# Cross-attention on one core: the loops of all five engines over the batches are written out

**Profiler page.** One profiled execution on the slowest core, in us unless ns is written; L12 is line 12 of the kernel. 1 busy time (PEld: TensorE's weight loads), 2 busy tenths in 40 slices (PEclk: granted clock), 3 DMA queues, 4 the chain that ended last, 5 costly groups with the idle time before them and its releaser, 6 DMA issues.

```text
span 1414.9 us, 27146 instructions
## 1 busy us (share of the span) xinstructions
PE 1346.5 (95%) x10566; PEld 1080.4 (76%) x10566; DVE 800.5 (57%) x1736; ACT 667.9 (47%) x1163; POOL 378.9 (27%) x278
## 2 busy tenths in 40 slices
PE   7999989999899999999999889988999999999998
PEld 4979879797797978889644446853468789999996
DVE  3674656746566467754747654574854334444445
ACT  4373542735436364452615643432244446666663
POOL 3412213131130312215033036730026730000021
PEclk9999999999999999999999989999999999999999
DMA  6212112111120212201320321102075369999993
GB/s 236 76 31 62 45 62 75 47 61 31 63 89 32 64 43 79 72 16 61 142 104 1 123 120 60 60 8 112 0 285 87 120 219 356 369 360 356 359 372 126
DMA packets 35984, 176.30 MB, mean 125 GB/s; under 512 B 8929, under 2 KB 9105, under 8 KB 27554
## 3 DMA queue, kind: packets, MB, share of 16 engines
q1 hardware_dynamic: 32930, 166.59, 33.0%
q0 software_dynamic: 2944, 8.17, 1.6%
HBM read 160.55 MB, written 14.20 MB: 124 GB/s over the span
## 4 chain that ended last, share of the span: by engine, by line
PE 39%; DVE 4%; POOL 3%; ACT 3%; issue 2%; DMA 0%; POOLq 0%; ACTq 0%; DVEq 0%
PE ps L1656 20%; PE ps L1689 16%; ACT arena L830 1%; POOL arena L686 1%; PE ps L1664 1%; DVE dU_lo L1613 1%; PE ps L2129 1%; POOL slot_rows L663 0%; PE ps L1779 0%; POOL u_lo L623 0%; POOL x L600 0%; DVE amax L1294 0%; DVE arena L1288 0%; DVE stats L1077 0%; ACT xnT L703 0%
## 5 line engine op out<-in xcount | busy, mean ns | idle before, releaser
L538 POOL TENSOR_TENSOR c_lo<-xn,c_hi 128x1024 fp32r<-128x1024 f32 x64 | 157.1, 2458 | 486.3 <-ACT c_hi L733 486.3
L1656 PE MATMUL ps<-arena 128*128 128x128 f32 (+4 forms) x1680 | 214.5, 299 | 4.8 <-DVE arena L1288 2.7
L1656 PEld LDWEIGHTS ps<-arena 128*128 128x128 f32 (+3 forms) x1680 | 175.4, 179 | 37.7 <-issue 24.2
L1689 PE MATMUL ps<-wv_hi,c_hi 128*128 128x256 f32 x512 | 149.6, 292 | 6.6 <-issue 6.6
L1689 PE MATMUL ps<-wv_lo,c_hi 128*128 128x256 f32 x512 | 146.3, 286 | 0.0
L1689 PE MATMUL ps<-wv_hi,c_lo 128*128 128x256 f32 x512 | 146.2, 286 | 0.0
L1779 PE MATMUL ps<-ident,arena 128*128 128x128 f32 x1024 | 136.2, 279 | 7.8 <-DVE arena L1154 6.1
L1170 DVE CUSTOM_DVE_ANT_0 arena<-ps,arena,mx 128x512 f32<-128x512 f32 x192 | 135.4, 747 | 7.0 <-issue 7.0
L1779 PEld LDWEIGHTS ps<-ident,arena 128*128 128x128 f32 x1024 | 109.8, 141 | 36.4 <-DVE arena L1154 13.4
L1613 DVE TENSOR_TENSOR dU_lo<-arena,dU_hi 128x1024 fp32r<-128x1024 f32 x76 | 88.0, 1220 | 83.7 <-ACT dU_hi L1026 83.7
L750 ACT ACTIVATE arena<-arena,negm 128x2048 f32<-128x2048 f32 x64 | 127.9, 1999 | 11.9 <-DVE negm L1180 11.9
(11 more groups left out here) (291 smaller groups left out, 2635.8 us busy)
## 6 DMA issues: line engine op xcount, KB each, us to landing
arena<-in_m SPq DMA_DIRECT2D x42, 2048.0 KB, 7.9
xn<-in_ctx SPq DMA_DIRECT2D x64, 512.0 KB, 3.5
arena<-in_w SPq DMA_DIRECT2D x8, 1024.0 KB, 7.1
y_rows<-arena SPq DMA_DIRECT2D x1, 7680.0 KB, 36.8
arena<-in_mask SPq DMA_DIRECT2D x4, 1024.0 KB, 4.9
y_rows<-arena SPq DMA_DIRECT2D x16, 256.0 KB, 7.5
arena<-in_wqkv SPq DMA_DIRECT2D x1, 3072.0 KB, 12.9
arena<-in_wm SPq DMA_DIRECT2D x1, 2048.0 KB, 7.3
```

The costliest lines, as they stand in the source:

```text
L538: nc.gpsimd.tensor_tensor(c_lo[:, n % 2, :, :], cx[n % 2], c_hi[:, n % 2, :, :].bitcast(F32), ALU.subtract)\
L1656: return nc.tensor.matmul(out, lhsT, rhs, start=(k == 0), stop=(k == n - 1))
L1689: ins = nc.tensor.matmul(out, x_(k), y_(k), start=start and k == 0 and i == 0, stop=stop and k == chunks - 1 and i == 2)
```

**Timings so far.**

| | before |
|---|---|
| median of 3 runs | 1414.82 us (1413.09 to 1416.41) |
| the profiled execution, its own time | 1416.65 us |
| its span in the trace | 1414.9 us |
| TensorE matmuls busy | 1346.5 us (95%) |
| VectorE busy | 800.5 us (57%) |
| ScalarE busy | 667.9 us (47%) |
| GpSimd busy | 378.9 us (27%) |
| instruction queues of the DMA, q8 and q14 | 1.28 MB and 0.26 MB |
| instructions recorded | 27146 |

**Task.**

```python
B, S, D, L, H, DH = 4, 128, 512, 2048, 16, 32
q = split_heads(layernorm(x) @ W_q.T + b_q)          # (B, H, 128, 32)
k = split_heads(ctx @ W_k.T + b_k)                   # (B, H, 2048, 32)
v = split_heads(ctx @ W_v.T + b_v)
s = where(mask == 0, -inf, q @ k^T * DH**-0.5)
o = merge_heads(softmax(s) @ v)
x = x + o @ W_o.T + b_o
# ... self-attention, experts, mixing, gated linear attention, experts
```

**Modification.** Each of the five `Fori` loops over batches becomes a Python loop, so that the bodies stand one behind the other with the batch number as a constant. The order of the work within each engine stays as it is.

```diff
@@ sync
-            with sp.Fori(0, B - 1) as b:
+            for b in range(B - 1):
                 for n in range(2, NH + 2):
                     load_ctx(b, n)
@@ gpsimd
-            with pool.Fori(0, B) as b:
+            for b in range(B):
                 for n in range(NH):
@@ scalar
-            with act.Fori(0, B - 1) as b:
+            for b in range(B - 1):
                 batch(b, False)
             batch(B - 1, True)
@@ vector
-            with dve.Fori(0, B - 1) as b:
+            for b in range(B - 1):
                 batch(b, False)
             batch(B - 1, True)
@@ tensor
-            with pe.Fori(0, B - 1) as b:
+            for b in range(B - 1):
                 batch(b, False)
             batch(B - 1, True)
```

**Estimate beforehand.** TensorE was taken to bound cross-attention; 12.3 us for jumps plus 3.5 us for VectorE waits made 15.9 us, and 1414.8 - 15.9 = 1398.9 us. It predicted 1399.2 us, range 1396 to 1404.

**Effect.** The edit saved 0.82% of the run time.

The kernel after takes 1404.17 us (median of 6, 1403.18 to 1406.6) against 1415.66 us for the one before (median of 6). The ratio is 0.9918 with a 95% interval of 0.9901 to 0.9934, so about 11.5 us faster. The forecast was 1399.2 us, in a range of 1396 to 1404.

A forecast was written before the change was run, and what follows sets the result against it.

The forecast's parts named there:

- 12.3 us in the two halves that begin with a jump back of TensorE: Cross-attention, first halves of 88.29 and 89.95 us against 82.95 in batch 3: both excesses, 5.34 + 7.00 us, should go.
- 3.5 us in four halves without one: Cross-attention, first half of batch 0 and second halves of batches 0 to 2: about 0.88 us each, estimated to be won.
- the 82.95 us that the batch already written out had shown: First half of batch 3 in cross-attention, entered without a jump, 630.36 - 547.41 us: the measure for halves without loops.
- the 0.88 us by which a half without a jump is longer in the loop: Cross-attention halves of 83.84 and 83.83 us against 82.95: put down to waits on loop-register values, on VectorE above all.
- the whole excess at the boundaries: Cross-attention, first halves after a jump: gaps of 2.74 and 3.82 us, the rest mostly matmuls at a lower granted clock.
- what comes after cross-attention ... should move forward as a whole: Everything behind cross-attention awaits its output or freed buffers, so the full 15.9 us should come off the 1414.8 us.

**Why the prediction was right in cross-attention and wrong in the time.**

**The mechanism in cross-attention was right, and its size in the trace.** The forecast was that writing the loops out takes 15.9 us from cross-attention: 12.3 us in the two halves that begin with a jump back of TensorE, and 3.5 us in four halves without one. Cross-attention went from 675.54 to 659.71 us, 15.83 us less, and the six halves (eight heads of a batch each) from the end of the first to the end of the seventh came out within 0.02 us of the 82.95 us that the batch already written out had shown. That the sum is right to 0.1 us owes something to luck, as it was read from the very execution that it is measured against. The four jumps of TensorE seen in two traces made their halves longer by 4.5 and 6.1 us, and by 4.9 and 2.6 us: with the second pair cross-attention would have been 3 us shorter before the change.

**The cause: the loops of TensorE and of VectorE, and only those.** With these two written out and the other three left as loops, the kernel took 1402.7 us, 0.9908 of the time before, with the same 659.7 us in cross-attention. The loop has two prices. At each of two batch boundaries TensorE jumps back and stands for 2.7 to 3.8 us with nothing to wait for; matmuls behind it were then started every 0.21 us in place of 0.12 for up to 4.6 us, at the lower level of the granted clock. And VectorE answers later within the loop: 0.30 us from the end of TensorE's scores to its mask, against 0.06 us written out.

The jump agrees with the Trainium skill, "Runtime: NRT & Kernel Launch", section on instruction fetch mechanics, which says that a taken branch out of the fetched window has to bring its target in before execution goes on, while straight code is brought in ahead. The traces have the gap behind all four jumps of TensorE between batches and none once the code is straight.

**VectorE's loop as the source of the 0.88 us by which a half without a jump is longer in the loop was right,** and is shown: with its loop alone written out, a half without a jump took 82.96 us, and with TensorE's alone it stayed at 83.84.

**What the prediction did not see is that the two jumps overlap.** It put the whole excess at the boundaries on TensorE's jump. Written out alone, TensorE then waited 2.4 us at each boundary for VectorE, which jumps back as well, and whose conversion of the mask then took 2.8 us in place of 1.2 beside an operation of GpSimd. The kernel took 1415.42 us, no less than before (ratio 1.0002, 0.9984 to 1.0019). VectorE's loop alone gave 1409.04 us (0.9961). As all the loops went together, this did not spoil the sum.

**The step that failed: "what comes after cross-attention ... should move forward as a whole".** It lost 5.3 us on the way, from 704.99 to 710.29 us in the two traces, and the time fell by 11.5 us and not by 15.9, just above the range. (The working of the prediction sums to 1398.9 us; the 0.3 us up to its 1399.2 have no term.) The 5.3 us are four terms: 1.5 us at the output projection (granted clock 0.85 in place of 1.00), 2.6 us in self-attention (0.84 in place of 0.94, and a wait for VectorE that is 0.4 us longer), 1.5 us in routing and the first experts, of which one VectorE operation of 1.13 us in place of 0.17, held up beside one of GpSimd, makes 0.95, and -0.3 us in all that follows, with a wait for a transfer in it that is 0.85 us longer. So three quarters of it, 4.1 us, lie in stretches in which TensorE ran the same matmuls at a lower granted clock.

The stretch behind cross-attention is no fixed length, which the prediction took it to be. In the four traces in which both loops are written out and nothing holds TensorE up, cross-attention takes 659.70 to 659.72 us; the rest, the same lines of the program in all eight traces, takes 704.3 to 711.1 us. Ten executions of the kernel with TensorE's loop alone written out spread over 13 us, the fastest at a granted clock of 0.988 and the slowest at 0.98. The Trainium skill's "TensorE: Matmul & The Clock Gate", Part 1, says that the gate's watch runs freely and is not set at a kernel's start, so that where the clock rises differs between executions; the traces agree, the same 32 matmuls of the query projection taking 16.74 us in one and 15.67 in another.

The granted clocks of all executions point the same way. Their mean was 0.9838 before (43 executions), 0.9847 after (6), 0.9856 with the two loops written out (5) and 0.9836 with TensorE's alone (10). The lower level being half the upper one (0.50 over the slow matmuls behind the jumps), that makes by estimate 46, 43, 40 and 46 us at the lower level in an execution. In the trace of the kernel before 10 us of it lay behind the two jumps, in the other three none lay in cross-attention. So writing the loops out took away the falls of the clock behind the jumps, but only 3 to 6 us of the time at the lower level, and with TensorE's loop alone none: most of it came back in the rest. At up to half a microsecond lost in each, the 7 us that came back after the change are worth up to 3.5 us. This, too, takes the traced cross-attention for that of all executions.

What stays open is why the loss leans one way. On the same assumption, with 1.7 to 1.9 us taken off the time for what lies outside the span, the median times leave 704.9 us for the rest before (31 runs) and 709.4 us after (6 runs), 707.8 us with two loops written out (5 runs). That the one kernel was traced in a lucky execution does not account for it. That the jumps cost less in most executions than in the traced one, by up to the 3 us above, would account for a part, and is not ruled out. About 1.2 us go with the written-out code: the longer wait in self-attention and the longer wait for the transfer stand in all six traces with the loop in question written out, and in neither of the other two. Moving the rest by 16.9 us with added matmuls did not bring it back (711.1 us in the trace), so its place in time alone is not the cause. That TensorE loses to its clock elsewhere what it no longer loses behind the jumps fits the granted clocks; it was tried by holding TensorE up where the jumps had been, but gaps of 2.03 us brought no fall of the clock, so no experiment shows it.

**What to carry to other kernels.**

Where one batch is written out and the others run in a loop, the trace holds the comparison already: take the same points in both, and the difference is the price of the loop in that execution; take several, as the jumps seen here cost from 2.6 to 6.1 us. Write out the loops of the engines that answer each other on the path together: TensorE's alone uncovered the jump of VectorE and gained nothing, and VectorE's alone gained 5.5 us. And do not carry a gain through a long tail of small dependent matmuls unchanged: give the tail a spread from several executions, here 7 us, and let the range reach to the side on which it can lose.

**What the runs showed of the hardware.**

- TensorE's jump back cost a gap of 2.38 to 3.82 us, not a fixed time; VectorE's a gap of 2.64 and 2.66 us, seen where TensorE's loop alone was written out. Not every jump costs: TensorE's loop over the last experts jumps back seven times between 1160 and 1390 us in the trace before, without a wait of TensorE there. The instruction traffic did not rise when the code became straight (1.20 MB against 1.28 on the larger queue).
- Idle stretches of 2.03 to 2.44 us within dense matmuls left the clock at its upper level, and those of 2.74, 3.18 and 3.82 us were followed by matmuls every 0.21 us in place of 0.12. But a wait of 1.39 us ahead of the output projection stands in all eight traces, and the clock fall there in only two, so the idle time alone does not tell.
- Two VectorE operations waited out one of GpSimd that had begun first. One on 16 columns took 1.12 to 1.13 us in the three traces in which GpSimd's addition of line 589 began 0.16 to 0.17 us ahead of it, and ended 0.03 to 0.04 us behind that; it took 0.17 us in the five in which GpSimd came later. The conversion of the mask took 2.79 and 2.81 us in place of 1.22 in the two places where GpSimd's subtraction had begun 0.7 us ahead of it.
